# Attention weights with the sending node on the partitions, rows spread through DRAM

## The diff under test

In the first seven of the eight rounds the weights are built as P[j, i], the sending node j on the partitions, so that they are the matmul's operand as they are. VectorE's transpose turns s1 and s2 in 32x32 blocks (turn.0); eight DMAs write them as rows to DRAM, and two DMAs bring each row of 1,024 back on all 128 partitions. GpSimd adds the mask to both (mask.0 to mask.3), VectorE takes the maximum over the senders from the s2 copy and forms leaky(s1 + max) on four columns a half, these tops go through DRAM in the same way (turn.1, tops.0) and VectorE subtracts them (sub) before one exponential per half. PT is left out, S as well. The last round keeps the old path. The order tables of both streams and their merge are new, and the DMA issues for loads and stores are items of the table now.

```diff
 LOOP = {
+    "B": """h.4 l.4 n.0+1 q.5 g.5 o.5 n.1+1 f.5 i.5 c.5 mask.0-1 t.5 w.5 h.5 x.6 top.0-1 l.5 n.2+1 q.6 g.6 mask.1-1
+        top.1-1 n.4+1 mask.2-1 f.6 i.6 c.6 o.6 t.6 w.6 h.6 turn.1-1 l.6 g.7 n.3+1 mask.3-1 add.0-1 o.7 i.7 t.7
+        w.7 n.6+1 h.7 l.7 x.8 q.8 g.8 tops.0-1 leaky.0-1 o.8 f.8 i.8 x.9 c.8 sub.0-1 n.5+1 t.8 w.8 n.8+1 h.8
+        n.7+1 l.8 q.9 o.9 exp.0-1 g.9 add.1-1 f.9 i.9 c.9 t.9 out.0-1 w.9 U.0+1 h.9 leaky.1-1 x.10 l.9 g.10
+        sub.1-1 o.10 exp.1-1 q.10 f.10 H.0+1 i.10 c.10 t.10 out.1-1 w.10 out.2-1 T.0 M.0+1 T.1 m.0 n.9+1 U.1+1
+        R.0+1 H.1+1 r.0+1 M.1+1 R.1+1 g.0+1 r.1+1 g.1+1 i.0+1 m.1 t.0+1 m.4 m.2 m.6 res.0+1 i.1+1 o.0+1 t.1+1
+        w.0+1 load.0+2 o.1+1 w.1+1 m.3 h.0+1 h.1+1 l.0+1 m.8 l.1+1 m.5 g.2+1 o.2+1 x.3+1 m.7 store.0-1 i.2+1
+        t.2+1 m.9 w.2+1 h.2+1 l.2+1 g.3+1 q.3+1 o.3+1 f.3+1 V.0 i.3+1 V.1 c.3+1 t.3+1 w.3+1 W.0 W.1 h.3+1 W.2
+        l.3+1 turn.0 g.4+1 rows.0 i.4+1 o.4+1 t.4+1 w.4+1 x.5+1""".split(),
...
@@ -275,8 +280,11 @@
             S.hT = sb("hT_" + c, [P, COLS])
             S.PT = S.hT
             S.WhX = sb("WhX_" + c, [P, GB, WX])
-            S.top = sb("top_" + c, [P, GB])
+            S.top = sb("top_" + c, [P, QUARTER])
+            S.others = S.hT
+            S.most = sb("most_" + c, [P, GB])
             S.rsum = sb("rsum_" + c, [P, GB])
+            S.turned = sb("turned_" + c, [P, QUARTER])
             S.ps = [ctx.enter_context(nc.psum_tensor(f"ps{j}_" + c, [P, BANK], fp32)) for j in range(NBANK)]
             S.norm = []
             for n, y in enumerate((S.hn, S.hn2)):
@@ -542,11 +566,15 @@
             elif kind == "out":
                 b = block(item)
                 lo, hi = TRIPLES[k]
-                wait_emptied(pe, S, block("PT.1" if hi > BB else "PT.0"))
+                if spreads(g):
+                    pe.wait_ge(S.exp_ready, g * 2 + (2 if hi > BB else 1))
+                else:
+                    wait_emptied(pe, S, block("PT.1" if hi > BB else "PT.0"))
+                weights = S.prob if spreads(g) else S.PT
                 take(pe, S, b)
                 for n in range(lo, hi):
                     last = mm(S.ps[b.bank][:, (n - lo) * (P + 1):(n - lo + 1) * (P + 1)],
-                              S.PT[:, n * P:(n + 1) * P], S.WhX[:, n, WH.start:WX],
+                              weights[:, n * P:(n + 1) * P], S.WhX[:, n, WH.start:WX],
                               start=(n == lo), stop=True, skip_group_check=True)
                 last.then_inc(S.filled, 1)
             elif kind == "bias" and k == 1:
@@ -607,6 +635,10 @@
                 empty(S.WhX[:, lo:hi, 0:ONE], ACT.Copy,
                       lambda ap: ap[:, 0:(hi - lo) * ONE].rearrange("p (b c) -> p b c", c=ONE))
             elif kind == "exp":
+                if spreads(g):
+                    act.wait_ge(S.lowered, g * 2 + k + 1)
+                    nc.scalar.activation(half(S.prob, k), half(S.prob, k), ACT.Exp).then_inc(S.exp_ready, 1)
+                    return
                 act.wait_ge(S.top_ready, g * 2 + k + 1)
                 for b in range(k * BB, (k + 1) * BB):
                     c = slice(b * P, (b + 1) * P)
@@ -731,21 +763,54 @@
                 else:
                     dve.wait_ge(S.h_hi_ready, g * (NSTEP - 1) + k + 1)
                     nc.vector.tensor_tensor(lo, whole, hi.bitcast(fp32), ALU.subtract).then_inc(S.h_split, 1)
+            elif kind == "turn":
+
+                wait_emptied(dve, S, S.block["W.2", 2, g])
+                if k == 1:
+                    dve.wait_ge(S.top_ready, 2 * g + 2)
+                    nc.vector.transpose(S.turned[:, :], S.top[:, :]).then_inc(S.turned_tops, 1)
+                    return
+                nc.vector.transpose(S.turned[:, :], S.WhX[:, :, 0:QUARTER // GB]).then_inc(S.turned_ready, 1)
             elif kind == "add":
-                b = block(f"S.{k}")
-                wait_filled(dve, S, b)
-                nc.vector.tensor_tensor(by_batch(half(S.prob, k), BB), by_batch(S.ps[b.bank][:, :], BB),
-                                        S.WhX[:, k * BB:(k + 1) * BB, S1:S1 + 1].to_broadcast([P, BB, P]), ALU.add)\
-                    .then_inc(S.emptied["dve"], 1)
+                s = by_batch(half(S.prob, k), BB)
+                first, second = (S.WhX[:, k * BB:(k + 1) * BB, n:n + 1].to_broadcast([P, BB, P]) for n in (S1, S2))
+                if spreads(g):
+                    dve.wait_ge(S.masked, g * 2 + k + 1)
+                    nc.vector.tensor_tensor(s, s, second, ALU.add).then_inc(S.scored, 1)
+                else:
+                    b = block(f"S.{k}")
+                    wait_filled(dve, S, b)
+                    nc.vector.tensor_tensor(s, by_batch(S.ps[b.bank][:, :], BB), first, ALU.add)\
+                        .then_inc(S.emptied["dve"], 1)
             elif kind == "leaky":
-                wait_emptied(dve, S, block(f"S.{k}"))
+                if spreads(g):
+                    dve.wait_ge(S.scored, g * 2 + k + 1)
+                else:
+                    wait_emptied(dve, S, block(f"S.{k}"))
                 s = half(S.prob, k)
                 nc.vector.scalar_tensor_tensor(s, s, ALPHA, s, ALU.mult, ALU.max).then_inc(S.leaky_ready, 1)
             elif kind == "top":
-                s = half(S.prob, k)
+                s = half(S.others if spreads(g) else S.prob, k)
+                c = slice(k * BB, (k + 1) * BB)
+                if spreads(g):
+
+                    dve.wait_ge(S.others_masked, g * 2 + k + 1)
+                    nc.vector.tensor_reduce(S.most[:, c], by_batch(s, BB), AX.X, ALU.max).then_inc(S.most_ready, 1)
+                    dve.wait_ge(S.most_ready, g * 2 + k + 1)
+                    nc.vector.tensor_tensor(S.most[:, c], S.most[:, c], S.WhX[:, c, S1], ALU.add)\
+                        .then_inc(S.sum_ready, 1)
+                    dve.wait_ge(S.sum_ready, g * 2 + k + 1)
+                    nc.vector.scalar_tensor_tensor(S.top[:, c], S.most[:, c], ALPHA, S.most[:, c], ALU.mult, ALU.max)\
+                        .then_inc(S.top_ready, 1)
+                    return
                 dve.wait_ge(S.leaky_ready, g * 2 + k + 1)
                 nc.vector.tensor_reduce(S.top[:, k * BB:(k + 1) * BB], by_batch(s, BB), AX.X, ALU.max,
                                         negate=True).then_inc(S.top_ready, 1)
+            elif kind == "sub":
+                s = half(S.prob, k)
+                dve.wait_ge(S.tops_in, (g + 1) * 16)
+                dve.wait_ge(S.leaky_ready, g * 2 + k + 1)
+                nc.vector.tensor_tensor(s, s, half(S.others, k), ALU.subtract).then_inc(S.lowered, 1)
             elif kind == "out":
                 b = block(item)
                 lo, hi = TRIPLES[k]
@@ -792,8 +857,13 @@
                 dve.wait_ge(late_in, 16)
                 dve.wait_ge(diag_ready, 1)
                 nc.vector.tensor_copy(ident16[:, :], ident[:, :]).then_inc(mask_ready, 1)
-                nc.vector.tensor_scalar(mask16[:, :], adj_sb, 0.0, MASKED, ALU.is_equal, ALU.mult)\
+                nc.vector.tensor_scalar(mask[:, :], adj_sb, 0.0, MASKED, ALU.is_equal, ALU.mult)\
                     .then_inc(mask_ready, 1)
+                dve.wait_ge(early_in, 16)
+                nc.vector.tensor_scalar(maskT[:, :], adjT_sb, 0.0, MASKED, ALU.is_equal, ALU.mult)\
+                    .then_inc(mask_ready, 1)
+                dve.wait_ge(mask_ready, 3)
+                nc.vector.tensor_copy(mask16[:, :], mask[:, :]).then_inc(mask_ready, 1)
         def pool_norm(pool, N, g, piece):
             if piece in (6, 7):
@@ -814,6 +884,70 @@
                 pool_norm(pool, S.norm[0], g, k)
             elif kind == "m":
                 pool_norm(pool, S.norm[1], g, k)
+            elif kind == "mask":
+                if g == 0:
+                    pool.wait_ge(mask_ready, 3)
+
+                came, rows, row_mask, signalled = ((S.others_in, S.others, mask, S.others_masked) if k < 2 else
+                                                   (S.rows_in, S.prob, maskT, S.masked))
+                pool.wait_ge(came, (g + 1) * 16)
+                s = by_batch(half(rows, k % 2), BB)
+                nc.gpsimd.tensor_tensor(s, s, row_mask[:, :].unsqueeze(1).to_broadcast([P, BB, P]), ALU.add)\
+                    .then_inc(signalled, 1)
+
+        def load_norm(sp, S, g, lo=0, hi=GB, landed=None):
+            if g > 0:
+                sp.wait_ge(S.norm[0].done, g * 2)
+            sp.dma_start(by_batch(S.norm[0].x[:, :])[:, lo:hi, :], x_v[:, group(S, g, lo, hi), :])\
+                .then_inc(landed or S.x_norm_in, 16)
+
+        def load_res(sp, S, g):
+            if g > 0:
+                wait_emptied(sp, S, S.block["T.1", 1, g - 1])
+            sp.dma_start(by_batch(S.x_res[:, :]), x_v[:, group(S, g), :]).then_inc(S.x_res_in, 16)
+
+        def store(sp, S, g, lo=0, hi=GB):
+            sp.wait_ge(S.emptied["dve"], max(S.block[f"out.{k}", k, g].emptying
```

(96 more changed lines are left out.)

63 lines of the change are left out of this document (27 added, 36 removed).

## The computation

```python
Wh = einsum('bnf,fo->bno', h, W)
s1 = Wh @ a1;  s2 = Wh @ a2
e = s1[:, :, None] + s2[:, None, :]          # e[b, i, j], i receives, j sends
e = where(e >= 0, e, 0.2 * e)
e = where(adj[None] == 0, -inf, e)
h_prime = einsum('bij,bjo->bio', softmax(e, -1), Wh)
```

## Where the time went without the edit

| | |
|---|---|
| time, median of 3 runs | 751.81 us (751.58 to 752.22) |
| the profiled execution | 753.02 us, its span 751.2 us |
| PE busy | 732.1 us (97%) |
| DVE busy | 646.0 us (86%) |
| ACT busy | 603.9 us (80%) |
| POOL busy | 126.4 us (17%) |
| DMA | 28.38 MB, mean 38 GB/s |
| chain of waits, by engine | PE 91%, DVE 4%, ACT 2%, DMA 1% |

### One profiled run, no edit

One profiled execution on the slowest core, in us unless ns is written; L12 is line 12 of the kernel. 1 busy time (PEld: TensorE's weight loads), 2 busy tenths in 40 slices (PEclk: granted clock), 3 DMA queues, 4 the chain that ended last, 5 costly groups with the idle time before them and its releaser, 6 DMA issues.

```text
span 751.2 us, 14184 instructions
## 1 busy us (share of the span) xinstructions
PE 732.1 (97%) x4918; PEld 668.9 (89%) x4918; DVE 646.0 (86%) x1806; ACT 603.9 (80%) x1365; POOL 126.4 (17%) x266
## 2 busy tenths in 40 slices
...
DMA packets 51094, 28.38 MB, mean 38 GB/s; under 512 B 976, under 2 KB 50512, under 8 KB 51024
## 3 DMA queue, kind: packets, MB, share of 16 engines
...
## 4 chain that ended last, share of the span: by engine, by line
PE 91%; DVE 4%; ACT 2%; DMA 1%; issue 1%; POOL 1%; SPq 0%; POOLq 0%; DVEq 0%; ACTq 0%
PE ps_b L477 7%; PE ps_b L489 7%; PE ps_b L478 7%; PE ps_a L489 7%; PE ps_a L477 7%; PE ps_a L478 7%; PE ps_a L416 4%; PE ps_b L502 4%; PE ps_b L503 4%; PE ps_b L510 4%; PE ps_a L510 4%; PE ps_a L502 3%; PE ps_a L503 3%; PE ps_b L416 3%; PE ps_a L522 2%; PE ps_a L449 2%
## 5 line engine op out<-in xcount | busy, mean ns | idle before, releaser
L593 ACT ACTIVATE gates_a<-ps_a,bias 128x256 f32<-128x256 f32 (+2 forms) x312 | 157.3, 566 | 41.7 <-PE ps_a L510 37.3
L593 ACT ACTIVATE gates_b<-ps_b,bias 128x256 f32<-128x256 f32 (+2 forms) x312 | 161.3, 567 | 35.3 <-PE ps_b L510 28.1
L477 PE MATMUL ps_a<-h_hi_a,W_hi 128*128 128x256 f32 (+2 forms) x312 | 105.8, 352 | 0.0
L477 PE MATMUL ps_b<-h_hi_b,W_hi 128*128 128x256 f32 (+2 forms) x312 | 103.7, 345 | 0.1
L478 PE MATMUL ps_a<-h_hi_a,W_lo 128*128 128x256 f32 (+2 forms) x312 | 98.8, 329 | 0.0
L478 PE MATMUL ps_b<-h_hi_b,W_lo 128*128 128x256 f32 (+2 forms) x312 | 98.7, 329 | 0.0
L489 PE MATMUL ps_a<-h_lo_a,W_hi 128*128 128x256 f32 (+2 forms) x312 | 73.3, 331 | 0.0
L489 PE MATMUL ps_b<-h_lo_b,W_hi 128*128 128x256 f32 (+2 forms) x312 | 72.9, 330 | 0.0
L803 POOL TENSOR_SCALAR neg_mean_b<-mv_b 128x4 f32<-128x4 f32 x32 | 10.8, 336 | 356.6 <-DVE mv_b L646 356.4
L502 PE MATMUL ps_b<-t_hi_b,W_hi 128*128 128x256 f32 (+2 forms) x192 | 65.4, 347 | 0.0
L477 PEld LDWEIGHTS ps_a<-h_hi_a,W_hi 128*128 128x128 f32 x312 | 58.9, 189 | 6.4 <-ACT gates_a L593 1.4
...
## 6 DMA issues: line engine op xcount, KB each, us to landing
...
```

The costliest lines, as they stand in the source:

```text
L477: mm(ps, W_hi[:, p - 1, 0, c], x_hi, start=True, stop=False)
L593: nc.scalar.activation(S.gate[scratch(k)][:, gate, 0:w], S.ps[b.bank][:, 0:w], ACT.Tanh, bias=bias[:, c:c + 1], scale=1.0 if gate == G els ...
```

## On the chip

The kernel now needs 3.0% more time.

| | before | after |
|---|---|---|
| time, median | 752.01 us (751.58 to 753.29, 4 runs) | 775.19 us (773.0 to 775.71, 4 runs) |
| the profiled execution | 753.02 us, span 751.2 | 773.0 us, span 771.1 |

The kernel is slower: after / before = 1.0303, 95% interval 1.0291 to 1.0315, or 23 us.

What follows compares the result with a forecast made beforehand. TensorE bound the kernel before, VectorE after: 79.49 us plus 4.8 of new work is 84.3 a round, plus 4 of waits 88.3 in place of 90; seven rounds save 12, so 751.8 - 12 = 740 us, range 718 to 762.

Steps and rivals of the forecast that it cites:

- TensorE bounds the kernel, and the change takes 6.4 us a round off it: In the steady 90 us TensorE is always busy; without transposes, score spreading and mask matmuls 83.6 us a round are left.
- VectorE gains 4.8 us of work a round: Per round of both streams: four 512-column subtractions, 2.8 us, plus eight tiny passes and four block turns, 2.0; 84.3 in all.
- So VectorE becomes the limit: In a changed round VectorE, with 84.3 us of work, limits the pace, a hair above TensorE's 83.6.
- Waits and collisions cost 4 us a round: Late inputs to a nearly full VectorE, collisions with GpSimd included, add 4 us a round.
- the sum: A changed round: VectorE's 84.3 us plus 4 of waits and collisions, 88.3 in place of 90.
- The strongest way to the other side, GpSimd's passes keeping VectorE waiting, 762 us, chance 0.3: GpSimd passes hold VectorE's two-SBUF-operand passes; three quarters of 9.4 us lost, round 91.4, time 762; chance 0.3.
- the estimate of 1.2 us for a mask pass: Each of eight GpSimd passes over 512 columns takes 1.2 us, 9.4 us a round.
- The DRAM detours mostly hide: The trips of score rows and tops through DRAM have several steps of slack and should mostly hide; no size given.

## Review

### Why the prediction was wrong

The forecast was 740 us, and the measured 775.19 lies 35 us above it and above the range's end of 762.

The main cause of the slowdown is GpSimd's mask passes, which add the adjacency mask to the score rows, 512 columns at a time. While one of them reads SBUF, VectorE's passes with two SBUF operands can be held until it ends: a pass over four columns took 684 ns on average, 1.20 us in one half of the cases and 0.16 in the other, and 163 ns with the mask passes cut to four columns. That cut alone took the kernel from 775.19 to 737.04 us, which is 2% faster than before the change. Idle additions over 512 columns, whose results nobody uses, put behind the short mask passes, brought 21 of these 38 us back; idle fills, about as long but without a read, 3.

- *TensorE bounds the kernel, and the change takes 6.4 us a round off it.* The mechanism was right, the size was off. Busy time of short matmuls counts their overlapped ends. In the trace of before, four score transposes and their mask matmul (L535, L537) have 0.60 and 0.38 us, but the next instruction starts 0.65 us behind the first of them:

```profile
301.59 0.60 PE L535 MATMUL ps_b<-ident,WhX_b 128*128 128x128 f32 x4
302.03 0.38 PE L537 MATMUL ps_b<-mask,ident 128*128 128x512 bf16 x1
302.24 1.02 PE L439 MATMUL ps_a<-U_a,early_sb 128*128 128x512 f32 x2
```

Two of a round's four such blocks take 0.65 us in this way and two 0.46; its four blocks of weight transposes take about 0.4 each. That is 3.7 to 4.2 us a round, an estimate, as the instruction behind a block can start late or early. TensorE's floor of a round was thus about 86 us (89.94 less that) and not 83.6, and the gain 26 to 29 us in seven rounds and not 44.6. With short masks a round came to 86.61.

- *VectorE gains 4.8 us of work a round.* The sizes held: subtractions of 683 ns, small passes of 163 to 170 when nothing holds them, turns of about 200.

- *So VectorE becomes the limit.* This did not hold. With whole masks, cutting the subtractions, 12 us of VectorE's busy time, left the kernel at 775.31. With short masks TensorE was busy for all of a stretch of 86.60 us and VectorE for 83.22.

- *Waits and collisions cost 4 us a round.* This is the step that failed. A round after the change is 91.93 us where the sum had 88.3; on its 84.3 us of VectorE's work that makes 7.6 us of waits and collisions in place of 4, and 5.3 of them vanish with the short masks. Over seven rounds the 3.6 us that the sum lacked make 25 of the 35. The collisions do not spread over VectorE's idle time, as an average of 79.5 busy in 90 suggests: the masks of a stream run end to end (5.3 us for stream A, from 354.18 us) just where LSTM gate passes and the input of TensorE's next block stand in VectorE's order. TensorE then idles 2.16 us there, 2.07 to 2.89 in six rounds, and behind four of these waits it runs on at a lower clock, which cost about 1.6 more in that round, set beside the one with short masks. The mean granted clock of the profiled run fell from 0.998 to 0.987.

- *The strongest way to the other side, GpSimd's passes keeping VectorE waiting, 762 us, chance 0.3.* That is what happened, but not in the way it was priced. Its round of 91.4 us was VectorE full, with 7.1 us lost; with the short masks VectorE's busy time fell by 30.9 us in all, 4.4 a round, and the rest of the loss is TensorE's waits and clock. So 91.4 beside the measured 91.93 is in part luck. So is the estimate of 1.2 us for a mask pass (measured 1.28 to 1.39): it was taken from a norm pass on four columns, and mask passes on four columns took 0.20 to 0.27. The Trainium skill, SBUF — State Buffer, "Who interferes with whom", says that a VectorE instruction with two SBUF inputs contends with a GpSimd instruction that reads SBUF, not with one that only writes it, and that 2-port modes of VectorE contend as well. For GpSimd passes over 512 columns the trace and the runs agree: 684 against 163 ns beside reading passes, 503 ns as usual for the gate pass beside fills, and two casts of 0.82 and 0.81 us beside fills where the others took at most 0.34. For passes over four columns they do not: the trace of before has GpSimd norm passes of 1.04 us and more, and a gate pass with two SBUF operands inside one took its usual 0.51 (GpSimd's spans in the profile are rough). So the trace of before did have GpSimd passes as long as those forecast, and showed no hold beside them; the length alone does not bring it.

- *The start was not in the sum.* The first T of stream A, its return to node order, comes 5.8 us later, from the new item order: with the old order there it came at 114.60, as before. Yet the total stayed at 774.1, so this delay explains nothing of the end as long as the masks are there.

- *The DRAM detours mostly hide.* Nothing contradicts it: with short masks, where the detours are kept, TensorE was busy throughout a round, and with whole ones VectorE idled 5.0 us in all for GpSimd's masks. A run without the detours was not made.

Open: why the whole mask passes cost 17 us more than idle additions of the same number. They are longer (1.28 to 1.39 us against 1.08), run end to end, and their results are waited for; no run separated these. The traces show two parts of it: VectorE was busy 701.1 us against 691.5 with the idle additions, and there TensorE's waits at the same place were 1.17 to 1.34 us in four rounds and its clock stayed at 1.00, while four stretches of 5 us at 0.66 cost the kernel with whole masks about 7 us, an estimate from 4 x 5 x 0.34. And of the 7 us that the old order gains at the start, most is lost in the next round even with short masks.
